# Attention softmax statistics turned in 32x32 blocks by VectorE instead of whole by TensorE, with a smaller spreading matrix, aligned loop heads and a split first load

**Profile.** One profiled execution on the slowest core, in us unless ns is written; L12 is line 12 of the kernel. 1 busy time (PEld: TensorE's weight loads), 2 busy tenths in 40 slices (PEclk: granted clock), 3 DMA queues, 4 the chain that ended last, 5 costly groups with the idle time before them and its releaser, 6 DMA issues.

```text
span 1888.7 us, 33227 instructions
## 1 busy us (share of the span) xinstructions
PE 1859.4 (98%) x9132; PEld 1532.5 (81%) x9132; DVE 1560.7 (83%) x2826; ACT 1207.9 (64%) x2403; POOL 995.3 (53%) x929
## 2 busy tenths in 40 slices
PE   9999999999999999999999999999998999999998
PEld 7888888888888888888888888888886778888886
DVE  5989899899999999989898989989997586745553
ACT  5777777777777777777777777777776411222221
POOL 1657576666666666666675756666657522201110
PEclk9999999999999999999999999999999999999999
DMA  4202021212121212111120212121117465301100
GB/s 134 55 25 68 25 67 31 61 39 63 30 67 34 62 29 62 37 55 42 49 68 24 69 29 62 34 57 39 47 34 273 132 231 196 122 23 45 45 23 23
DMA packets 111484, 123.38 MB, mean 65 GB/s; under 512 B 17360, under 2 KB 74704, under 8 KB 109264
## 3 DMA queue, kind: packets, MB, share of 16 engines
q1 hardware_dynamic: 105392, 108.98, 19.9%
q10 hardware_dynamic: 4640, 8.13, 1.3%
q0 software_dynamic: 1280, 4.20, 0.6%
HBM read 88.11 MB, written 33.16 MB: 64 GB/s over the span
## 4 chain that ended last, share of the span: by engine, by line
PE 91%; DVE 3%; DMA 3%; issue 1%; ACT 1%; POOL 1%; SPq 0%; DVEq 0%; ACTq 0%; POOLq 0%
PE bank L921 9%; PE bank L923 9%; PE bank L922 9%; PE bank L987 7%; PE bank L953 7%; PE bank L954 7%; PE bank L989 7%; PE bank L952 6%; PE bank L988 6%; PE bank L1567 3%; PE bank L1568 3%; PE bank L1551 3%; PE bank L1552 3%; PE bank L1298 2%; PE bank L1299 2%; PE bank L1300 2%
## 5 line engine op out<-in xcount | busy, mean ns | idle before, releaser
L616 POOL TENSOR_TENSOR lo_odd<-p_odd,p_hi 128x512 fp32r<-128x512 f32 (+1 forms) x352 | 393.0, 1129 | 283.4 <-DVE bank L851 112.1
L616 POOL TENSOR_TENSOR lo_even<-p_even,p_hi 128x512 fp32r<-128x512 f32 (+3 forms) x288 | 324.9, 1142 | 211.4 <-ACT p_hi L643 85.6
L921 PE MATMUL bank<-x_hi,w_hi 128*128 128x512 f32 x768 | 320.2, 417 | 1.0 <-DVE w_lo L768 0.6
L821 DVE TENSOR_TENSOR top<-bank,top 128x512 f32<-128x512 f32 (+2 forms) x528 | 308.8, 585 | 10.3 <-ACT p_odd L643 7.2
L923 PE MATMUL bank<-x_hi,w_lo 128*128 128x512 f32 x768 | 301.7, 393 | 0.0
L922 PE MATMUL bank<-x_lo,w_hi 128*128 128x512 f32 x768 | 301.1, 392 | 0.0
L987 PE MATMUL bank<-p_hi,v_hi 128*128 128x512 f32 (+3 forms) x640 | 248.3, 388 | 1.9 <-POOL lo_odd L616 1.2
L952 PE MATMUL bank<-q_hi,k_hi 128*128 128x512 f32 (+3 forms) x640 | 232.5, 363 | 1.2 <-DVE top L821 1.0
L989 PE MATMUL bank<-p_hi,v_lo 128*128 128x512 f32 (+3 forms) x640 | 233.2, 364 | 0.0
L953 PE MATMUL bank<-q_lo,k_hi 128*128 128x512 f32 (+3 forms) x640 | 233.0, 364 | 0.0
L954 PE MATMUL bank<-q_hi,k_lo 128*128 128x512 f32 (+3 forms) x640 | 232.8, 364 | 0.0
(11 more groups left out here) (148 smaller groups left out, 3992.5 us busy)
## 6 DMA issues: line engine op xcount, KB each, us to landing
rinv_all<-rinv_scratch SPq DMA_DIRECT2D x64, 256.0 KB, 4.0
z_scratch<-z_raw SPq DMA_DIRECT2D x64, 256.0 KB, 2.4
zt_raw<-z_scratch SPq DMA_DIRECT2D x8, 1024.0 KB, 8.2
wo_t<-wo_scratch ACTq DMA_DIRECT2D x7, 1024.0 KB, 9.9
zt_first<-z_scratch SPq DMA_DIRECT2D x6, 1024.0 KB, 8.4
w_raw<-in_wk SPq DMA_DIRECT2D x16, 256.0 KB, 3.1
w_raw<-in_wv SPq DMA_DIRECT2D x16, 256.0 KB, 3.8
f_raw<-in_w SPq DMA_DIRECT2D x16, 256.0 KB, 4.2
```

The source lines that it names most:

```text
L616: pool.tensor_tensor(slot(s, n, True)[:, 0:w], slot(s, n)[:, 0:w], p_hi[:, n % PRING, 0:w].bitcast(F32), ALU.subtract).then_inc(lo_done, 1)
L921: nc.tensor.matmul(out[:], w_hi[:, col, c, :], x_hi[:, c, blk], start=(c == 0), stop=False)
```

**Old kernel.**

| what | value |
|---|---|
| median of 3 runs | 1889.73 us (1888.36 to 1890.23) |
| profiled execution: its time | 1890.5 us |
| profiled execution: span | 1888.7 us |
| TensorE (PE) busy | 1859.4 us, 98% |
| VectorE (DVE) busy | 1560.7 us, 83% |
| ScalarE (ACT) busy | 1207.9 us, 64% |
| GpSimd (POOL) busy | 995.3 us, 53% |
| chain of waits, share of PE | 91% |

**Reference program.**

```python
q = einsum('bpd,hde->bphe', x, W_Q) + b_Q        # x: 1 x 2048 x 512, 16 heads of 128; k and v alike
scores = einsum('bqhe,bkhe->bhqk', q, k) / sqrt(128)
scores = where(causal, scores, -100000.0)
z = einsum('bkhe,bhqk->bqhe', v, softmax(scores))
x = layernorm(x + einsum('bqhe,hed->bqd', z, W_O) + b_O)
x = layernorm(x + gelu(x @ ternary(w1).T + b1) @ ternary(w2).T + b2)   # 2048 wide inside
```

**Patch.** The reduction over partitions is done in two steps. VectorE transposes `top` (and the sums) in blocks of 32x32 and reduces each row of a block, which leaves 128 x 16; one TensorE transpose makes 16 x 128 of it, and a small reduction on 16 partitions ends it. The matrix `diag` keeps 128 rows, but only its first 16 are written, now by GpSimd, from a constant `blocks`. `top` has one buffer instead of two. The reciprocals lie on 16 partitions x 32, which makes the store and the GpSimd normalisation dense. The loops over heads get `head_slot={engine: 0}`. The first z tile of the projection is loaded as three quarters and then the last quarter. Positions in `AFTER` and `TAIL` are new.

```diff
-    copy=1.45, exp=1.2, hi=2.05, sum=1.2, lo=2.25, total=0.45, tsum=0.8, rinv=0.9, z=0.5, norm=1.2,
-    early=0.05, diag=1.9, tmax=2.2, top=0.55, after=0, vx=0, v=0.75, w0=1.5, w1=2.45, sep=0.2)
+    copy=1.2, exp=0.95, hi=1.65, sum=1.6, first=0.75, lo=1.75, total=0.5, part=0.8, tsum=1.6, rinv=1.65, z=0.5, norm=2.15,
+    early=0.05, diag=2.85, turn=1.65, most=1.95, tmax=2.95, top=0.05, after=1.35, vx=0, v=0.75, w0=1.45, w1=2.8, sep=0.2)
...
-TAIL = dict(wo=0.05, wo_step=1.8, wo0=3.5, zt=(0.5, 11.0, 17.5), hi=(4.4, 12.9, 22.0), hstep=1.2, lo=0.05,
-            fill=(4.1, 15.0, 25.0), step=1.1, thr=22.0, zt3=20.5, split3=33.5)
+TAIL = dict(wo=2.3, rest=2.6, wo_step=1.6, wo0=3.5, zt=(0.1, 6.6, 18.9), hi=(5.4, 13.3, 26.8), hstep=1.4, lo=0.05,
+            fill=(6.3, 14.6, 28.4), step=0.9, thr=19.8, zt3=22.1, split3=36.2)
...
-        with nc.Fori(Head.LEAST, H - 2, 2, engines=(eng.engine,), hint_back_edge=True) as h:
+        with nc.Fori(Head.LEAST, H - 2, 2, engines=(eng.engine,), hint_back_edge=True, head_slot={eng.engine: 0}) as h:
...
-                    sp.dma_start(rinv_dram.rearrange("(p j) -> p j", p=P), rinv[:]).then_inc(rinv_saved, 16)
+                    sp.dma_start(rinv_dram.rearrange("(b q) -> b q", q=SQ), rinv[0:NB, :]).then_inc(rinv_saved, 16)
...
+                elif kind == "diag":            # gpsimd; the same item is gone from vector
+                    head.wait(pool, top_ready, GROUPS, n + 1)
+                    head.wait(pool, shift_full, GROUPS, n)
+                    pool.tensor_tensor(diag[0:NB, :].rearrange("p (b q) -> p b q", q=SQ),
+                                       blocks[0:NB, :].rearrange("p (b a) -> p b a", a=1).to_broadcast([NB, NB, SQ]),
+                                       top16[0:NB, n % 2, :].rearrange("p (a q) -> p a q", a=1
+                                                                       ).to_broadcast([NB, NB, SQ]),
+                                       ALU.mult).then_inc(diag_ready, 1)
...
-                    pool.tensor_tensor(z_raw[:, n % 2, :].rearrange("e (j p) -> e j p", p=P),
-                                       z_raw[:, n % 2, :].rearrange("e (j p) -> e j p", p=P),
-                                       rinv_all[:].rearrange("e (p j) -> e j p", p=P), ALU.mult).then_inc(z_normed, 1)
+                    pool.tensor_tensor(z_raw[:, n % 2, :], z_raw[:, n % 2, :], rinv_all[:], ALU.mult
+                                       ).then_inc(z_normed, 1)
...
+                elif kind == "turn":            # vector
+                    head.wait(dve, max_done, len(MAXED), max_rank[ENDS[n] - 1])
+                    head.wait(dve, most_ready, GROUPS, n)
+                    dve.transpose(top_t[:], top[:]).then_inc(top_turned, 1)
+                elif kind == "most":
+                    head.wait(dve, top_turned, GROUPS, n + 1)
+                    dve.tensor_reduce(most4[:], top_t[:].rearrange("p (b k) -> p b k", k=SQ), AX_X, ALU.max
+                                      ).then_inc(most_ready, 1)
                 elif kind == "top":
                     head.wait(dve, tmax_full, GROUPS, n + 1)
-                    dve.tensor_reduce(top4[:, n % 2, :], ring_bank(("tmax", n))[:].rearrange("q (j k) -> q j k", k=P), AX_X,
+                    dve.tensor_reduce(top16[0:NB, n % 2, :],
+                                      ring_bank(("tmax", n))[0:NB, 0:P].rearrange("b (a q) -> b q a", q=SQ), AX_X,
                                       ALU.max).then_inc(top_ready, 1)
...
-                    op = dve.tensor_copy(total[:], acc[:])
-                    op.then_inc(total_ready, 1)
+                    dve.transpose(turned[:], acc[:]).then_inc(sum_turned, 1)
+                elif kind == "part":
+                    head.wait(dve, sum_turned, GROUPS, n + 1)
+                    dve.tensor_reduce(part4[:], turned[:].rearrange("p (b k) -> p b k", k=SQ), AX_X, ALU.add
+                                      ).then_inc(part_ready, 1)
...
-                    dve.tensor_reduce(total4[:], acc[:].rearrange("q (j k) -> q j k", k=P), AX_X, ALU.add
-                                      ).then_inc(total4_ready, 1)
+                    dve.tensor_reduce(total16[0:NB, :], acc[0:NB, 0:P].rearrange("b (a q) -> b q a", q=SQ), AX_X,
+                                      ALU.add).then_inc(total16_ready, 1)
...
-                    dve.reciprocal(rinv[:], total4[:]).then_inc(rinv_ready, 1)
+                    dve.reciprocal(rinv[0:NB, :], total16[0:NB, :]).then_inc(rinv_ready, 1)
...
-                    for j in range(GROUPS):
-                        last = nc.tensor.transpose(ring_bank(("tmax", n))[:, j * P:(j + 1) * P],
-                                                   top[:, n % 2, j * P:(j + 1) * P], ident[:])
-                    last.then_inc(tmax_full, 1)
+                    nc.tensor.transpose(ring_bank(("tmax", n))[0:NB, 0:P], most4[:], ident[:]).then_inc(tmax_full, 1)
...
-                    for j in range(GROUPS):
-                        last = nc.tensor.transpose(acc[:, j * P:(j + 1) * P], total[:, j * P:(j + 1) * P], ident[:])
-                    last.then_inc(tsum_full, 1)
+                    nc.tensor.transpose(acc[0:NB, 0:P], part4[:], ident[:]).then_inc(tsum_full, 1)
...
+        if i == 0:
+            hs = slice(0, (PIECES - 1) * HP)
+            sp.dma_start(to[:, hs, :], z_dram[0, 0, :, hs, :]).then_inc(z_most_loaded, 16)
+        else:
+            sp.dma_start(to[:], z_dram.rearrange("g i e h q -> (g i) e h q")[i, :, :, :]).then_inc(z_loaded[i % 4], 16)
+
+    def zt_rest(sp):
+        hs = slice((PIECES - 1) * HP, PIECES * HP)
+        sp.dma_start(zt_raw[:, hs, :], z_dram[0, 0, :, hs, :]).then_inc(z_loaded[0], 16)
```

More of the change, by code:

```diff
@@ L40 @@
 PRING = 4
+SQ = 32
 WARM = 42
@@ L139, in head_items @@
         for eng, js in sum_plan(g):
-            put(S_AT + first_tile(g) + js[-1] + LAG - LEAD + AFTER["sum"], "sum", g, eng, js)
+            late = AFTER["first"] if g == 0 and js == (0,) else 0
+            put(S_AT + first_tile(g) + js[-1] + LAG - LEAD + AFTER["sum"] + late, "sum", g, eng, js)
         last = S_AT + ENDS[g] - 1
         top = at[("tmax", g)][0]
+        put(last + AFTER["turn"], "turn", g)
+        put(last + AFTER["most"], "most", g)
         put(top, "tmax", g)
@@ L149, in head_items @@
         put(end + AFTER["total"], "total", g)
+        put(end + AFTER["part"], "part", g)
         put(end + AFTER["tsum"], "tsum", g)
@@ L206, in last_frame @@
     extra = [(TAIL["wo"] + TAIL["wo_step"] * n, ("wo_get", n)) for n in range(WO_LOADS)]
-    extra += [(0.2, ("wo_raw0",)), (TAIL["wo0"], ("wo_first",)), (0.4, ("bo_load",))]
+    extra += [(0.2, ("wo_raw0",)), (TAIL["wo0"], ("wo_first",)), (TAIL["rest"], ("zt_rest",)),
+              (TAIL["rest"] + 0.1, ("bo_load",))]
     for i in range(TAIL_TILES):
@@ L257 @@
 class Map:
-    ZONES = {"x": 64, "w": 18, "even": 24, "k": 16, "v": 16, "odd": 32, "pt": 16, "q": 16, "own": 5}
+    ZONES = {"x": 64, "w": 18, "even": 24, "k": 16, "v": 16, "odd": 32, "pt": 16, "q": 16, "own": 5.75}
     def __init__(self, nc):
@@ L265, in __init__ @@
             self.next[zone] = at
-            at += kib * 1024
+            at += int(kib * 1024)
         self.start = dict(self.next)
@@ L311, in attention_stage @@
     p_hi = sb("pt", "p_hi", [P, PRING, BANK], F32R)
-    top = sb("pt", "top", [P, 2, BANK])
-    total = sb("pt", "total", [P, BANK])
+    top = sb("pt", "top", [P, BANK])
+    top_t = sb("pt", "top_t", [P, BANK])
+    turned = sb("pt", "turned", [P, BANK])
     diag = sb("pt", "diag", [P, BANK], F32R)
@@ L330, in attention_stage @@
     mask_bf = sb("own", "mask_bf", [P, P], BF16)
-    top4 = sb("own", "top4", [P, 2, GROUPS])
-    total4 = sb("own", "total4", [P, GROUPS])
-    rinv = sb("own", "rinv", [P, GROUPS])
+    NB = BANK // SQ
+    blocks = sb("own", "blocks", [P, NB])
+    most4 = sb("own", "most4", [P, NB])
+    part4 = sb("own", "part4", [P, NB])
+    top16 = sb("own", "top16", [P, 2, SQ])
+    total16 = sb("own", "total16", [P, SQ])
+    rinv = sb("own", "rinv", [P, SQ])
     score, ring = banks[0:SBANKS], banks[SBANKS:SBANKS + 2]
@@ L359, in attention_stage @@
     max_done = sem("max_done")
+    top_turned = sem("top_turned")
+    most_ready = sem("most_ready")
     tmax_full = sem("tmax_full")
@@ L368, in attention_stage @@
     sum_dve = sem("sum_dve")
-    total_ready = sem("total_ready_s")
+    sum_turned = sem("sum_turned")
+    part_ready = sem("part_ready")
     tsum_full = sem("tsum_full")
-    total4_ready = sem("total4_ready")
+    total16_ready = sem("total16_ready")
     rinv_ready = sem("rinv_ready")
@@ L538, in run @@
                     if n == 0:
-                        sp.wait_ge(z_stored[0], 16 * (2 * (H - 1) + 1))
+                        sp.wait_ge(unit_full, len(UNITS) * H)
+                        sp.wait_ge(z_stored[0], 16 * 2 * (H - 1))
                     elif n == 1:
@@ L546, in run @@
                     tail["zt_load"](sp, n)
+                elif kind == "zt_rest":
```

(63 more changed lines are left out.)

**Forecast.** TensorE, busy 1348.9 of 1360 us, was taken as the bound; 36 (transposes) + 4 (z tile) - 3 (collisions) = 37 us off, at most 41, upper half likelier: 1889.7 becomes about 1851 us, range 1838 to 1870.

**Outcome.** Change in run time: -2.2%.

The kernel after takes 1848.52 us (median of 4, 1846.74 to 1851.21) against 1889.98 us before, measured beside it: ratio 0.9779, 95% interval 0.9767 to 0.9792, 41.5 us less. The profiled execution took 1847.84 us with a span of 1846.0 us.

The account below looks back on a forecast made before the run.

Parts of the forecast that it names:

- come off the end one for one: Head loop: TensorE time removed shortens the kernel, as long as VectorE keeps up; 33 to 40 us from 128 places.
- Size of a single transpose: Maxima and sums, 16 heads x 4 groups: one transpose for four saves 0.26 to 0.31 us a place, 33 to 40 us.
- The first z tile in parts: Start of the projection: TensorE waited once 5.9 us for the tile's split; 4 us taken off.
- Collisions: An allowance of 3 us given back against the gain, with no place in the kernel named.
- VectorE's work unchanged at 3.3 us a group: Maxima and sums: two transposes, two reduces (near 0.69 us each), three tiny operations (near 0.18) equal the old 3.3 us.
- The way to the other side: VectorE f32 transposes cost three times a copy, 1.3 us more each: VectorE bounds, kernel near 1920 us; slower had chance 0.06.
- GpSimd has room: The diag product moved to GpSimd fits there, since GpSimd is busy 884.6 of 1360 us.
- Loop heads: Aligned heads of the head loops: no gain, as TensorE shows no time worth naming there.

**Why the prediction was right, and which of its terms were not.**

**The main cause is the time of the 384 transposes that TensorE no longer does.** The forecast was that they come off the end one for one, because TensorE was busy 1348.9 of 1360 us. With each of the remaining transposes issued four times and all else of the new kernel kept, the time went from 1848.5 to 1891.2 us, that of before (ratio 1.0002). With three of four transposes taken out of the old kernel and nothing else changed it went from 1890.4 to 1851.5 us. The first is 42.7 us and the second 38.9 us, of a gain of 41.5 us. In the timeline four transposes and a product took 0.67 us before and one and a product 0.35 us after, and 128 x 0.32 = 41.0 us. All that is new besides, with the transposes put back, comes to nothing (1891.2 against 1890.4 us).

**Size of a single transpose, the term that was sized too small.** The sum took 36 us, about the middle of 33 (0.26 us a place) and 40 (0.31 us a place), since a lone transpose might cost 0.05 us more than a lone mask product. It does not: with one product behind it it takes 0.35 us, the mask 0.36. The top of the bracket was the answer. A plain product of 512 columns takes 0.23 us from start to start, so four transposes cost 0.44 us on top and one costs 0.12: 0.11 us each either way.

**The first z tile in parts, taken for 4 us: measured nothing.** With the tile loaded whole again the kernel took 1847.6 us against 1848.5. The step that failed is to book a wait of TensorE (5.9 us) as the gain of an earlier load. ScalarE works its list in order, and an item ahead of the first split of the z tile needs another load, that of the first head of `wo`, which the change put behind the z tile's. ScalarE stood 4.2 us for that instead of 5.5 us for the z tile, and TensorE waited 4.7 + 2.5 us in place of 5.9. In the 4.7 us GpSimd also makes two low parts for the attention ahead of the z tile's (2.5 us), which it did not do before. The wait also costs clock: behind it the granted clock is 0.50, the level of 1.2 GHz, for 4 us in either kernel (1430.3 to 1434.3 before, 1393.9 to 1397.8 after), and the product step is 0.43 instead of 0.23 us. After, the clock is at 0.50 already from 1388.3 to 1388.8, behind the 2.5 us, so the shorter last wait won nothing there either. The Trainium skill's page "TensorE: Matmul & The Clock Gate", section "Part 1: The HAM clock gate", has a level of 1.2 GHz beside 2.4 GHz; the trace agrees.

**Collisions, taken for 3 us: none in the loop.** TensorE has no wait between 160 and 1030 us of the kernel after, and its waits in the whole kernel are what they were (20.3 against 20.0 us). So the sum of 36 + 4 - 3 = 37 us met 41 + 0 - 0: two terms missed by 4 and 3 us with opposite signs, and that they nearly cancel is luck. The sum itself gives 1852.7 us; 1851 leaned towards its upper half.

**VectorE's work unchanged at 3.3 us a group: 3.61 by the rows.** The two transposes cost 0.69 and 0.70 us, as forecast from a copy. The Trainium skill's page "VectorE: DVE Perf Modes", section "The three transpose paths", says that a VectorE transpose works on blocks of 32x32 only, and gives 311 ns for 128x128 in bf16; this trace has 694 ns for 128x512 in f32, which is less for an element, and the measured one is the one to use here. The miss is in the small operations, taken for 0.18 us each: 0.27 and 0.26 for the reduces of 16x128 and 0.34 for the reciprocal of 16x32. It cost nothing: TensorE does not wait in the loop, and VectorE's busy time a head fell from 80.7 to 79.6 us all the same (from 81.5 to 81.1 in the loop alone). Its share from 120 to 1480 us is 91.5%, where 93% was forecast; in the loop alone it is 93%. Why the other operations got shorter (the running maximum 575 instead of 585 ns) was not tested.

**The way to the other side.** The prediction priced a VectorE transpose that is 1.3 us dearer at 1920 us, by adding the time to VectorE's total, and said that 0.5 us more each would only eat a part of the gain. Neither was measured. With each transpose issued twice, 0.7 us more each, the kernel took 1899.1 us: the whole gain and 8.7 us besides were gone, though VectorE was still idle 4% of the time. The prediction's way of counting would have found no loss: 1225 + 128 x 0.7 = 1315 us is still under the 1319 us (1360 less 41) that TensorE keeps. In proportion to the measured 50.6 us, 0.5 us each would cost 36 us, an estimate: still a part of the gain, but most of it. The step that failed is to reason from VectorE's total. It works its list in order against a full TensorE, and a product of TensorE that waits for a result of VectorE is a deadline. The same holds for diag, for which the prediction only noted that GpSimd has room: back on VectorE, close ahead of its use, the kernel took 1866.6 us, 18 us more, by one deadline a head, late by 1.1 us. The move is thus a part of what keeps the gain, in this new order; the old order, with one transpose in four and diag on VectorE, did without it (1851.5 us).

**Loop heads: nothing, as forecast.** Without the alignment 1850.0 us against 1848.5, inside the spread of either, and 86.98 us a head.

**What to carry to other kernels.**

When one engine is busy all the time, price what leaves it by the distance of starts around it (0.67 against 0.35 us here), not by the duration of an instruction (0.27), and multiply: it came out within a microsecond. An engine at 93% beside it is not 7% free: look for the place where its in-order list meets the full engine with no slack, since what is put in front of that place is paid in full. A wait for a load is only won when the other items in the waiting engine's list have their data too: a load moved forward in a queue puts another one back.

**What was not expected of the hardware.**

- A VectorE transpose of f32 in 32x32 blocks runs at the speed of a plain pass: 0.69 us for 128x512 from SBUF, 0.70 from PSUM, where the reduce of that size takes 0.67.
- A transpose of 128x16 on TensorE takes the time of one of 128x128: four of them and a product take 0.67 us with either, and a single one lasts 0.27 us with either.
- A product on only 16 partitions costs nearly what one on 128 does: on VectorE diag took 1.02 us for 16x512 and 1.05 for 128x512. On GpSimd it took 1.04 us for 16x512, where an f32 product of 128x512 (the normalisation of z) takes 1.30.
- With three of four transposes left out of the old kernel, TensorE stood 0.5 to 1.4 us at three of the five jumps back of the loop, waiting for no other engine, where the same loop had no such wait before. Why was not tested.
